# DLRM tower: ten tables looked up on TensorE instead of eleven

### What does this kernel compute?

```python
e = jnp.stack([tbl_0[ids[:, 0]], ..., tbl_25[ids[:, 25]]], axis=1)
all_vecs = jnp.concatenate([dense_proj[:, None, :], e], axis=1)
interactions = jnp.einsum('bnd,bmd->bnm', all_vecs, all_vecs)
rows, cols = np.triu_indices(27, k=1)
z = jnp.concatenate([dense_proj, interactions[:, rows, cols]], axis=1)
h = jnp.concatenate([z, r_dense_proj], axis=1)
h = jnp.maximum(h @ W_top1 + b_top1, 0.0)   # 607 x 512
h = jnp.maximum(h @ W_top2 + b_top2, 0.0)   # 512 x 256
y = h @ W_top3                              # 256 x 1
```

### Which lines change?

Table 5 leaves the last group of looked-up tables and becomes a gathered table, so all four units hold four tables and GpSimd issues 64 gathers. Slots move accordingly: the dense vector's slot goes from 19 to 27. Low parts are taken by whole tables instead of halves. Each look-up of a pair multiplies its first three chunks with the high parts before it asks for the low parts. The padding columns of `xT` are written by ScalarE instead of VectorE, those of `gram` by four DMAs of zero rows of the weights instead of a VectorE memset, and the addition of the two dense weight blocks moves behind the first tile's copies. The first table arrives in three pieces instead of four. One-hots of the last group are built one table and 256 columns at a time. Five idle matmuls are put ahead of the second tile's dot products, and one unit of ScalarE moves ahead of the copies beside it.

```diff
-HOT_GROUPS = [[1], [0, 9], [12, 16], [17, 19], [22, 25], [4, 5]]
+HOT_GROUPS = [[1], [0, 9], [12, 16], [17, 19], [22, 25], [4]]
 HOT_SLOTS = [29, 20, 10, 22, 24, 26]
 SLOT_COPIES = {29: 0, 20: 1, 10: 28}
-UNITS = [[2, 3, 6, 7], [8, 10, 11, 13], [14, 15, 18, 20], [21, 23, 24]]
+UNITS = [[2, 3, 5, 6], [7, 8, 10, 11], [13, 14, 15, 18], [20, 21, 23, 24]]
 UNIT_SLOTS = [2, 6, 12, 16]
-DENSE_SLOT = 19
+DENSE_SLOT = 27
...
+    AHEAD = 3
...
-    PIECES = [(0, 2), (2, 5), (5, 8), (8, 10)]
+    PIECES = [(0, 2), (2, 5), (5, 10)]
...
         def hi_done(j, half):
-            return 2 * j + half + 1 + (len(PIECES) - 2) if j > 0 else (2, 4)[half]
+            return len(PIECES) + 2 * (j - 1) + half + 1
...
             sp.dma_start(idx[:, 0, :], ids[:, 0, :]).then_inc(idx_first, 16)
+            load_first(sp, 0)
             load_first(sp, 1)
-            load_first(sp, 3)
             sp.dma_start(idx[:, 1:, :], ids[:, 1:, :]).then_inc(idx_rest, 16)
...
-            sp.wait_ge(lo_ready, 2 * TABLES_TO[2])
+            sp.wait_ge(lo_ready, TABLES_TO[2])
...
+            sp.wait_ge(lo_ready, TABLES_TO[3])
+            for g in range(4):
+                rows = slice(QUAD * g + SLOTS, QUAD * g + QUAD)
+                sp.dma_start(gram[rows].rearrange("p r c b -> p r (c b)"), w1_pairs[rows, 0:2, :]
+                             ).then_inc(gram_zeroed, 16)
...
-                for c in range(PC[p]):
+                for c in range(AHEAD):
                     pe.wait_ge(one_hot_ready, BUILT_TO[p - 1] + c + 1)
                     if c == 0:
                         pe.wait_ge(hi_ready, hi_done(TABLES_TO[p] - 1, 1))
-                        pe.wait_ge(lo_ready, 2 * TABLES_TO[p])
-                    hot = one_hot[:, (SLOT_AT[p] + c) % RING]
+                    for i in range(len(HOT_GROUPS[p])):
+                        nc.tensor.matmul(ps_big[:, 2 * (p % 2) + i, :], part_of(hi, p, i, c),
+                                         one_hot[:, (SLOT_AT[p] + c) % RING, i, :], start=(c == 0), stop=False)
+                pe.wait_ge(lo_ready, TABLES_TO[p])
+                for c in range(AHEAD):
+                    for i in range(len(HOT_GROUPS[p])):
+                        last = nc.tensor.matmul(ps_big[:, 2 * (p % 2) + i, :], part_of(lo, p, i, c),
+                                                one_hot[:, (SLOT_AT[p] + c) % RING, i, :], start=False, stop=False)
+                    last.then_inc(one_hot_used, 1)
+                for c in range(AHEAD, PC[p]):
+                    pe.wait_ge(one_hot_ready, BUILT_TO[p - 1] + c + 1)
                     for i in range(len(HOT_GROUPS[p])):
                         for part in (hi, lo):
                             last = nc.tensor.matmul(ps_big[:, 2 * (p % 2) + i, :], part_of(part, p, i, c),
-                                                    hot[:, i, :], start=(c == 0 and part is hi),
+                                                    one_hot[:, (SLOT_AT[p] + c) % RING, i, :], start=False,
                                                     stop=(c == PC[p] - 1 and part is lo))
...
             def stay_warm(where, n):
+                if where is ps_t[1]:
+                    pe.wait_ge(xT_act, moved_by_act(NU * 2))
...
-            look_up_first(hi, 0)
-            look_up_first(lo, 0)
-            spread_ids(5, 8)
-            look_up_first(hi, 1)
-            spread_ids(8, NT)
-            look_up_first(lo, 1)
+            look_up_first(hi)
+            spread_ids(5, NT)
+            look_up_first(lo)
...
             transpose_unit(8)
+            stay_warm(ps_t[1], 5)
             dot_products(1)
...
                     if p == LAST:
-                        at = bass.ts(c // PC[p], HALF)
-                        dst, src = half_slot(c)[:, 0:two], src[:, :, at]
-                nc.vector.tensor_scalar(dst, src, row, None, ALU.is_equal).then_inc(one_hot_ready, 1)
-
-            def take_lo(p, i, half):
+                        pieces = [(half_slot(c)[:, i], ids_b[:, first + i, bass.ts(c // PC[p], HALF)])
+                                  for i in range(two)]
+                    else:
+                        pieces = [(one_hot[:, n % RING, 0:two], ids_b[:, first:first + two])]
+                for dst, src in pieces:
+                    last = nc.vector.tensor_scalar(dst, src, row, None, ALU.is_equal)
+                last.then_inc(one_hot_ready, 1)
+
+            def take_lo(p, i):
                 j = TABLES_TO[p] - len(HOT_GROUPS[p]) + i
-                n = PC[p] // 2
-                cs = slice(half * n, half * n + n)
-                dve.wait_ge(hi_ready, hi_done(j, half))
-                if p == 2 and i == half == 0:
+                dve.wait_ge(hi_ready, hi_done(j, 1) if p > 0 else len(PIECES))
+                if p == 2 and i == 0:
                     dve.wait_ge(group_sums, 1)
-                nc.vector.tensor_tensor(part_all(lo, p, i)[:, cs], raw[p][:, i, cs],
-                                        part_all(hi, p, i)[:, cs].bitcast(fp32), ALU.subtract).then_inc(lo_ready, 1)
+                nc.vector.tensor_tensor(part_all(lo, p, i), raw[p][:, i], part_all(hi, p, i).bitcast(fp32),
+                                        ALU.subtract).then_inc(lo_ready, 1)
...
-                if c in (4, 8):
-                    take_lo(0, 0, c // 8)
                 build(0, c)
-            for c in range(PC[1]):
-                if c < 4:
-                    take_lo(1, c // 2, c % 2)
-                build(1, c)
-            nc.vector.memset(xT[:, :, SLOTS:], 0.0).then_inc(xT_padded, 1)
-            for p in range(2, NG):
-                build(p, 0)
-                for c in range(1, 2 * PC[p] if p == LAST else PC[p]):
-                    if c <= 2 * len(HOT_GROUPS[p]):
-                        take_lo(p, (c - 1) // 2, (c - 1) % 2)
-                    if p == LAST and c == PC[p] - 2:
-                        nc.vector.memset(gram[:], 0.0).then_inc(gram_zeroed, 1)
-                    if p == LAST and c == PC[p]:
-                        dve.wait_ge(w1_in, 48)
-                        nc.vector.tensor_tensor(w1d[:, 0, :], w1d[:, 0, :], w1d[:, 1, :], ALU.add
-                                                ).then_inc(w1d_added, 1)
+            take_lo(0, 0)
+            for p in range(1, NG):
+                for c in range(2 * PC[p] if p == LAST else PC[p]):
+                    if c in (1, 3)[:len(HOT_GROUPS[p])]:
+                        take_lo(p, c // 2)
                     build(p, c)
-
             dve.wait_ge(bias_in, 32)
-            dve.wait_ge(gram_zeroed, 1)
+            dve.wait_ge(gram_zeroed, 64)
             take_main(0, 0, LEFT)
             take_main(0, 0, RIGHT)
             take_main(0, 1, LEFT)
             take_main(0, 1, RIGHT)
             take_over(0, 0)
             take_over(0, 1)
+            dve.wait_ge(w1_in, 48)
+            nc.vector.tensor_tensor(w1d[:, 0, :], w1d[:, 0, :], w1d[:, 1, :], ALU.add).then_inc(w1d_added, 1)
...
+            act.wait_ge(still_ready, 1)
+            copy(xT[:, :, SLOTS:], still[:, 0:QUAD - SLOTS].unsqueeze(1).to_broadcast([P, B, QUAD - SLOTS])
+                 ).then_inc(xT_padded, 1)
...
             relu1(1, 3)
+            take_unit(12)
             take_over(2, 3)
-            take_unit(12)
```

More of the change, by code:

```diff
@@ L329, in spread_ids, with look_up_first @@
                                      start=True, stop=True).then_inc(ids_spread, 1)
-            def look_up_first(part, half):
+            def look_up_first(part):
                 n = PC[0]
-                for c in range(half * n // 2, half * n // 2 + n // 2):
+                for c in range(n):
                     if part is hi:
@@ L336, in look_up_first @@
                         pe.wait_ge(hi_ready, [i for i, (a, e) in enumerate(PIECES) if a <= c][-1] + 1)
-                    elif c == half * n // 2:
-                        pe.wait_ge(lo_ready, half + 1)
+                    elif c == 0:
+                        pe.wait_ge(lo_ready, 1)
                     last = nc.tensor.matmul(ps_big[:, 0, :], part_of(part, 0, 0, c), one_hot[:, c // 2, c % 2, :],
@@ L342, in look_up_first @@
                         last.then_inc(one_hot_used, 1)
-                if part is lo and half == 1:
+                if part is lo:
                     last.then_inc(group_sums, 1)
@@ L368, in look_up_half @@
                     pe.wait_ge(hi_ready, hi_done(NT - 1, 1))
-                    pe.wait_ge(lo_ready, 2 * NT)
+                    pe.wait_ge(lo_ready, NT)
                 n = PC[LAST]
@@ L538, in build @@
                 if p == 0:
-                    dst, src = one_hot[:, c // 2, c % 2, :], ids_b[:, 0, :]
+                    pieces = [(one_hot[:, c // 2, c % 2, :], ids_b[:, 0, :])]
                 else:
@@ L549, in build @@
                     two = len(HOT_GROUPS[p])
-                    dst, src = one_hot[:, n % RING, 0:two], ids_b[:, TABLES_TO[p] - two:TABLES_TO[p]]
+                    first = TABLES_TO[p] - two
                     if p == LAST:
```

(27 more changed lines are left out.)

### Where does the old version spend its time?

The page is one execution under the profiler, slowest core; times in us unless marked ns, Lnnn a source line. Parts: engine busy times, 40 slices in busy tenths (PEclk is TensorE's granted clock), DMA queues, the critical chain, the costliest instruction groups (busy, mean ns, idle before and its releaser), DMA issues.

```text
span 109.9 us, 2648 instructions
## 1 busy us (share of the span) xinstructions
PE 103.5 (94%) x1063; PEld 91.6 (83%) x1063; DVE 77.3 (70%) x179; ACT 58.0 (53%) x138; POOL 65.5 (60%) x68
## 2 busy tenths in 40 slices
PE   6879999949999999999999999999999899999992
PEld 6537888828888888899999999999989798999970
DVE  4299999999999999999916903965089421893121
ACT  0894747999429539152416853844065621663110
POOL 3787777877777777887877777777777100000000
PEclk9995899999999999999999999999999999999999
DMA  2999999999999982111112122222122100000000
GB/s 42 242 248 232 253 259 276 270 246 258 258 227 332 331 231 64 40 51 42 33 46 54 49 54 48 63 57 52 49 54 66 30 6 0 6 0 0 0 0 1
DMA packets 6576, 12.55 MB, mean 114 GB/s; under 512 B 2819, under 2 KB 3831, under 8 KB 6437
## 3 DMA queue, kind: packets, MB, share of 16 engines
q1 hardware_dynamic: 4314, 8.12, 29.1%
q0 software_dynamic: 1920, 3.94, 13.8%
q10 hardware_dynamic: 330, 0.34, 0.9%
HBM read 12.39 MB, written 0.00 MB: 113 GB/s over the span
## 4 chain that ended last, share of the span: by engine, by line
PE 73%; DVE 18%; ACT 4%; ACTq 2%; issue 1%; DVEq 0%
PE ps_big L358 20%; PE ps_big L427 14%; PE ps_m L451 13%; DVE one_hot L554 11%; PE ps_m L464 6%; DVE lo L563 6%; PE ps_t L405 5%; PE ps_m L378 5%; PE ps_big L378 4%; PE ps_m L449 4%; ACTq L268 1%; ACT L723 1%; PE ps_t L476 1%; PE ps_m L476 1%; ACT table_mem L253 1%
## 5 line engine op out<-in xcount | busy, mean ns | idle before, releaser
L315 POOL DMA_INDIRECT vecs<-in_tbl,idx x60 | 64.7, 1078 | 19.2 <-issue 18.0
L554 DVE TENSOR_SCALAR one_hot<-ids_b,row_no 125x1024 fp32r<-125x1024 int16 (+1 forms) x62 | 35.7, 621 | 2.1 <-ACT ids_b L723 2.1
L358 PE MATMUL ps_big<-one_hot,hi 125*128 125x512 f32 x64 | 25.3, 395 | 1.5 <-DVE lo L563 1.5
L358 PE MATMUL ps_big<-one_hot,lo 125*128 125x512 f32 x64 | 25.0, 390 | 0.0
L246 DVE COPY table_mem<-ps_big 30x128 f32<-30x128 f32 x32 | 9.0, 282 | 12.0 <-PE ps_big L427 11.4
L692 ACT CAST hi<-table_mem 125x512 fp32r<-125x512 f32 (+1 forms) x20 | 11.5, 642 | 11.1 <-PE ps_big L358 6.5
L451 PE MATMUL ps_m<-table_mem 128*128 128x128 f32 x128 | 16.9, 275 | 0.0
L427 PEld LDWEIGHTS ps_big<-xT 128*64 128x64 f32 x512 | 15.3, 138 | 0.7 <-issue 0.3
L427 PE MATMUL ps_big<-xT 128*64 128x54 f32 x512 | 15.8, 220 | 0.0
L563 DVE TENSOR_TENSOR lo<-table_mem,hi 125x512 fp32r<-125x512 f32 (+1 forms) x22 | 15.6, 710 | 0.0
L451 PEld LDWEIGHTS ps_m<-table_mem 128*128 128x128 f32 x128 | 15.6, 192 | 0.0
(11 more groups left out here) (62 smaller groups left out, 112.1 us busy)
## 6 DMA issues: line engine op xcount, KB each, us to landing
table_mem<-in_tbl SPq DMA_DIRECT2D x8, 448.0 KB
table_mem<-in_tbl SPq DMA_DIRECT2D x2, 560.0 KB
table_mem<-in_w_pairs SPq DMA_DIRECT2D x1, 1024.0 KB, 15.2
vecs<-in_tbl,idx POOLq DMA_INDIRECT x60, 2.9
table_mem<-in_W_top SPq DMA_DIRECT2D x2, 256.0 KB, 11.1
table_mem<-in_W_top SPq DMA_DIRECT2D x1, 512.0 KB, 13.9
table_mem<-in_tbl SPq DMA_DIRECT2D x8, 52.0 KB
dense_s<-in_dense SPq DMA_DIRECT2D x1, 256.0 KB, 7.9
```

The costliest lines, as they stand in the source:

```text
L315: nc.gpsimd.indirect_dma_start(vecs[:, t % 2, COLD.index(f), :], None, tables[f], bass.IndirectOffsetOnAxis(ap=idx[:, t, f:f + 1].bitcast( ...
L358: last = nc.tensor.matmul(ps_big[:, 2 * (p % 2) + i, :], part_of(part, p, i, c), hot[:, i, :], start=(c == 0 and part is hi), stop=(c == P ...
L554: nc.vector.tensor_scalar(dst, src, row, None, ALU.is_equal).then_inc(one_hot_ready, 1)
```

### What were the times without the change?

| | |
|---|---|
| time, median of 3 | 111.87 us |
| profiled execution: time, span | 111.85 us, 109.9 us |
| TensorE matmul busy | 103.5 us (94%) |
| VectorE busy | 77.3 us (70%) |
| ScalarE busy | 58.0 us (53%) |
| GpSimd busy | 65.5 us (60%) |
| mean granted clock of TensorE | 0.984 |

### Did it help?

The kernel now needs 3.1% more time.

The changed kernel takes 115.79 us (median of four, 114.72 to 117.05) against 111.88 us before. The ratio is 1.031, 95% interval 1.027 to 1.034: slower by 3 in 100. Its profiled execution took 116.15 us with a span of 114.3 us, against 111.85 and 109.9 us.

What follows compares the result with a forecast made beforehand. GpSimd's gathers, issued without waiting, were taken to bound the end: four more delay the last dot products, +4.9 us, with up to 1 us returned and up to 2 us lost to the clock; 116.5 us, 8 in 10 between 114.0 and 118.5.

Steps and rivals of the forecast that it cites:

- The gathers arrive just in time in the kernel before: End of kernel before: last gather lands at 87.5 us, last seven transposes start at 87.14 us, so no slack.
- Four gathers more start the last one 5.0 us later: GpSimd's queue: four added gathers at 1.26 us each start the last at about 89.6 us instead of 84.64 us.
- GpSimd gets back up to 1 us where VectorE does less: Beside the last one-hots, where one gather took 2.47 us: fewer VectorE operations may return up to 1 us.
- The addition of weights, counted as shed: VectorE's work: an addition was listed, with two paddings and the low parts' small operations, as taken away.
- The way to the other side: First 56 us: gather spacing falls to 1.25 us, TensorE's saving wins, near 109 us; faster by over 0.5%: 0.08.
- The gathered rows land 2.9 us after the issue: Each gather's landing, 2.9 us after issue; it put the last landing at 92.5 us after the change.
- The clock may dip for up to 2 us: After TensorE's waits for units 14 and 15: the granted clock may dip, costing up to 2 us.
- TensorE runs 6 to 8 us earlier: Look-ups on TensorE: 4.9 us saved in the last group plus some 3 us at the second pair of tables.
- The saving at the second pair of tables: Start of the second pair: first chunks multiplied by high parts alone, with less VectorE work, save some 3 us.
- TensorE cannot use its lead: End of kernel: TensorE's order puts the last dot products ahead of the last layers, so its lead is unused.
- The part behind the last dot products is unchanged: After the last dot products: everything behind them stays as before, so their later start adds 4.9 us.

### Why the prediction held, and which of its terms were off

The forecast was slower, 116.5 us, between 114.0 and 118.5; measured were 115.79 us. The main cause is the one it named: GpSimd issues the gathers one after another without a pause, the last unit's rows already arrived just in time in the kernel before, and four gathers more push the last unit (the last tables of the last tile that TensorE transposes), and with it the last tile's dot products, behind everything that TensorE saves: these started at 92.57 us instead of 88.98. It is shown from both sides: four gathers taken away from the changed kernel brought it from 115.79 to 110.14 us, four added to the kernel before brought that from 111.9 to 117.23 us, and with table 5 back among the look-ups the rest of the change took 109.56 us.

Point by point:

- *The gathers arrive just in time in the kernel before.* Nearly so, but not for the reason given: what released the last seven transposes at 87.14 us was ScalarE's copy of an earlier unit, and the last gather's rows, there at about 87.1 us, were wanted only by the last three of the seven, at an estimated 87.6 us (0.11 us for each transpose ahead of them). The gathers had some 0.5 us of room.
- *Four gathers more start the last one 5.0 us later.* In the changed kernel the 60th gather starts at 82.23 us and the 64th at 87.22 us, 4.99 us apart: as forecast.
- *GpSimd gets back up to 1 us where VectorE does less.* Mis-sized. The 60th gather started at 84.64 us before and at 82.23 us after, 2.4 us earlier, so the 64th started only 2.6 us later than the last one before. The size lay in the last group's stretch. In the kernel before, seven gathers from 43.53 to 55.91 us took 1.04 to 2.47 us each, beside the low parts' subtractions and one-hots of 2 x 256 columns. In the changed kernel the one table left in the last group has one-hots of 256 columns, and the seven gathers from 44.40 us on took 0.94 or 0.95 us: 3.6 us returned. Another 1.2 us were lost, above all in one gather that started at 42.07 us, inside the last subtraction, and took 2.02 us. The addition of weights, counted as shed, had only moved to 59.19 us, and the gather that started beside it took 1.31 us. Putting the wide one-hots back into the changed kernel with table 5 looked up again moved the last gather from 80.71 to 85.27 us in the profiled executions, about half of it beside the wide one-hots themselves.
- *The way to the other side: the gathers' spacing in the first 56 us falls to 1.25 us.* It came in part. The 37th gather started at 53.14 us instead of 55.91; at 1.25 us all along it would have been 2.89 + 36 x 1.25 = 47.9 us.
- *The gathered rows land 2.9 us after the issue.* It was 2.48 us for the last one, and 2.4 to 2.5 us for the last three of the kernel before; the 2.9 us are the median of all 60.
- *The clock may dip for up to 2 us.* It did. TensorE stood for 2.35 and 4.33 us before its last two units' transposes, and the granted clock then was 0.50 from 89.7 to 92.5 us, the lower of its two levels, 1.2 GHz. Transposes, layer-2 half and dot products took 1.11, 1.71 and 4.75 us in place of 0.66, 0.89 and 3.87 us with the waits filled by idle matmuls; from landing to the end of the dot products that is 7.6 us against 5.4 us, 2.2 us. The Trainium skill, "TensorE: Matmul & The Clock Gate", section "What's actually happening", says of this: "the default state is throttled, and activity releases the throttle." The trace agrees: 0.50 after the waits, 1.00 once the waits held matmuls.
- *TensorE runs 6 to 8 us earlier.* Mis-sized; it was 4 us. The first tile's dot products start at 50.34 us in place of 54.47, and the second tile's at 59.26 in place of 63.77. Two terms were too large. The saving at the second pair of tables was put at 3 us; that pair started at 23.03 us in place of 24.60, because its start then waited for the table's transfer (landed at 18.16 us), ScalarE's rounding, and its copies of the first look-up and of the indices. And the second half's look-up, 2.4 us shorter, lay between the first and the second tile's dot products, where VectorE's copies out of PSUM hold TensorE anyway: from the end of the one to the start of the other it was 5.4 us before and is 5.0 us now. The error did not reach the time, since the whole lead is waited away.
- *TensorE cannot use its lead.* So it was: it stood 6.7 us for the rows of the last two units. With 60 gathers, looking up ten tables (110.14 us, with one table not gathered and another's rows transposed in its place) was no better than looking up eleven (109.56 us).
- *The part behind the last dot products is unchanged.* 17.0 us from their end to the end of the span, before and after.

That the time came within 0.7 us of the forecast is in part luck, as two errors met: the last gather was 2.4 us less late than the 5.0 us of the sum, and the clock took 2.2 us back. Nor are the 116.5 us the sum of the forecast's own terms: 111.9 us and 4.9 us, less up to 1 and plus up to 2 us, give 115.8 to 118.8 us.

### What carries over to other kernels?

Before work is moved to an engine that looks 60% busy, look at whether it ever pauses for another engine: GpSimd's idle time here, after its first wait for the indices, was 0.3 us ahead of each gather and nothing else, so it was full, and each gather added stood with its whole 1.25 us at the end of the queue (4.99 us for the last four). An engine that is 94% busy can be spared 4 us of work for nothing if the next thing in its order waits for the full one. Test the parts of a bundled change one by one: the rest of this one, without the table's move, is 2.1% faster (ratio 0.979, 0.977 to 0.981).

### What was not expected of the hardware?

- A gather that started well inside one of VectorE's subtractions for the low parts lasted, in these traces, until the subtraction was over and a gather's time beyond it. In the changed kernel there were four such, started at 8.68, 11.18, 14.34 and 42.07 us; they took 2.19, 1.53, 1.13 and 2.02 us, and each ended 0.8 us behind the subtraction's end. Six that started 0.13 to 0.16 us ahead of one took 1.02 to 1.05 us. The last of the four, with its subtraction (VectorE's timeline, then GpSimd's):

```profile
41.80 1.48 DVE L580 TENSOR_TENSOR lo<-table_mem,hi 125x1280 fp32r<-125x1280 f32 x1
42.07 2.02 POOL L321 DMA_INDIRECT vecs<-in_tbl,idx  x1 [0.30 <-issue]
```

- One-hots slow the gathers by their form more than by VectorE's being busy. Beside one-hots of 1,024 columns a gather took mostly 0.94 to 1.02 us, beside those of 2 x 256 columns alone 1.28, 1.28 and 2.47 us, beside those of 256 columns alone 0.94 or 0.95 us, though VectorE had no pause there (34 operations in 10.6 us in the changed kernel with table 5 looked up again). The narrow operation took 0.31 us, the wide one 0.40 us, so VectorE pays for GpSimd's pace: 40 x 0.31 = 12.4 us in place of 20 x 0.40 = 8.0 us. That kernel's trace shows no wait of TensorE for these narrow one-hots.
- The Trainium skill, "GPSIMD Engine Reference", section "1. Specifications", gives GpSimd's SBUF interfaces as shared with VectorE, with contention where VectorE runs in a 2-port mode or reads two inputs from SBUF. The trace agrees for two inputs: the subtraction reads the table and its high part, and held the gather at 42.07 us for 1.1 us. For the one-hots, which read one input, the slow gathers beside the wide form (1.28 to 2.47 us against 0.94 or 0.95 us) would fit a 2-port mode. That the narrow operation leaves such a mode is not shown; from 0.67 us at 1,024 and 0.40 us at 512 columns a straight line gives an estimate of 0.27 us at 256 columns, and 0.31 us were measured.
- GpSimd's pace differs between executions of the same order of gathers: in the changed kernel the last one started at 87.22 us, with idle matmuls in TensorE's waits at 86.56 us, and one gather that took 1.31 us at 59 us in the first trace took 0.99 us in the second. The four times of the changed kernel spread from 114.72 to 117.05 us, those of the kernel before, taken with them, from 111.84 to 112.25 us; that the gathers make the spread is not shown, and in a later set one of eight executions of the kernel before took 114.45 us.
